# VectorE work of an eight-core hybrid layer kernel put on other engines, with idle matmuls and a new written order

## The chip, the cores and the metric

The kernel runs on the 8 cores of one Trainium2 chip. Each core takes one of the eight sequences (512 tokens of 128 features) through the whole block; the cores exchange nothing. The metric is the device time of the slowest core in microseconds (us). Engines are named as the profile names them: PE is TensorE, DVE is VectorE, ACT is ScalarE, POOL is GpSimd, SP is the queue of SyncE, which issues transfers.

## The reference

Four residual steps on x (8, 512, 128), all in float32:

```
x = x + deltanet(layernorm(x))     # 8 heads of 16, two decays a head, gates, then its own layer norm
x = x + layernorm(x) @ sign(weight).T
x = x + attention(layernorm(x))    # 16 heads of 8, rotary angles, causal softmax, projection
x = x + layernorm(x) @ sign(weight).T

# deltanet, a step of its scan for token t, head h, decay j:
S = S * beta_eff[j] + g_t * outer(k_t, v_t)
z = z * beta_eff[j] + g_t * k_t
y_t = sum_j softmax(mix_t)[j] * (q_t . S[j]) / (q_t . z[j] + 1e-6)
# beta_eff = min(sigmoid(beta_t) * r_h, 0.9999); q and k are elu(.) + 1
```

## The kernel before

A core's 512 tokens are four tiles (c = 0 to 3) of 128. The scan works in blocks of 64 tokens, two a tile, with decays as exponentials of differences of summed logarithms.

**Front.** x, constants and weights are loaded. Tokens are normed (`norm`), turned by PE (`front`), and multiplied with the gate, value, query and key weights (`project`, `features`). DVE and ACT make the logarithms of the decays from the gates (`gate`), PE sums them with a triangle, and DVE splits the sums into three bfloat16 parts, `lpart`. Beside that DVE builds constants (`setup_scan`) and prepares the later weights (`setup`).

**Scan.** For each tile and half of the heads `exponents` fills a bank of PSUM with the exponents of a block's decays: a matmul of the masks `own` with `xe` (each head's copy of `lpart`, written by `decay_rows`: DVE makes tile 0's, POOL those of tiles 1 to 3) and one of `lown` with `hotm`. ACT takes their exponential (`dec`), DVE multiplies it with the products of keys and queries (`am`), PE multiplies with the values (`within`, `by_token`, `across`), and seven states go through `update`, `advance` and POOL's `spreads`. `outputs` divides by the denominator (`ytmp`) and adds the two decays (`ytok`).

**Middle.** `mid(c)`, for each tile in turn: `ytok` is turned, copied, multiplied with `wout`; `hres`, a norm, `x1`, a norm, the sign product, `x2`, a norm, `x2n`, then queries, keys and their rotated copies in one bank of PSUM. DVE adds the bias and multiplies by the angles in four instructions (`roped_qk`), adds the halves (`qkf`), and splits the result into three bfloat16 parts: on DVE for tiles 0 and 3, on ACT and POOL for 1 and 2. DVE adds the value bias (`va`).

**Exchange.** SP writes the parts of a tile to DRAM, six transfers, waits until all have landed, and reads them back in another shape: one transfer for the queries (`qs`, 288 KB), three for the keys (`ks`, 96 KB each).

**Attention.** For each tile `maxima` (scores for the row maximum, reduced by DVE), `maxima_rows` (the maxima as two bfloat16 parts, `mparts`, turned by PE), `attn` (scores with the maximum taken off inside the product, and ACT's exponential), `values`, and `end` with projection, residual, norm, sign product and the output transfer. A tile's keys serve the later tiles.

The order on each engine is written out by hand: `interleave` takes one step of a stage for each letter of `PE_ORDER`, `ACT_ORDER`, `DVE_ORDER` and `POOL_ORDER` (m, o, w, z are `mid` of tiles 0 to 3; x, t, a, v, e the parts of attention; c, g, k, u, d, s, y, q those of front and scan). An engine runs its steps in just that order and waits at semaphores.

## Time and profile before

| | us |
|---|---|
| median of 3 runs | 127.12 (125.86 to 127.22) |
| the profiled execution's own time | 126.87 |
| its span on the slowest core (core 3) | 124.7 |
| spans of the eight cores | 120.0 to 124.7 |
| mean granted clock of PE on core 3 | 0.919 |

| engine, core 3 | busy us | share of the span |
|---|---|---|
| PE | 95.1 | 76% |
| DVE | 86.1 | 69% |
| ACT | 62.3 | 50% |
| PE weight loads | 62.9 | 50% |
| POOL | 32.9 | 26% |

The span lies between the first and the last instruction of a core; the time of an execution is 2.2 us longer. A granted clock of 1.00 is 2.4 GHz, 0.50 is 1.2 GHz. Moments are counted in us from the start of the span. A start plus a duration gives an instruction's end; a row that holds several instructions gives the time from the first's start to the last's end.

### The profile page before, as it was taken

The page shows a single profiled execution, that of the slowest core. Times are in us where ns is not written, and L with a number is a line of the kernel's source. Part 1 is how long each engine was busy: PE and PEld are TensorE (multiplying, and loading weights), DVE is VectorE, ACT ScalarE, POOL GpSimd, SP SyncE. Part 2 cuts the span into 40 slices and gives each one's busy share as a digit, 9 for nine tenths or more (in the row PEclk, how much of TensorE's full clock was granted, in tenths as well). Part 3 has the DMA queues.
Part 4 walks back from the last instruction along what each step waited for, and adds up shares of the span by engine and source line. Part 5 has one row for each costly group of instructions (what it writes and reads, how often), then busy time and mean ns, then how long its engine had stood idle before and what let it go on. Part 6 is the DMA issues. An engine that isn't in the chain of part 4 may idle for free.

```text
span 124.4 us, 3599 instructions; the slowest of 8 cores (120.0 to 124.7 us)
## 1 busy us (share of the span) xinstructions
PE 93.9 (75%) x1100; PEld 63.0 (51%) x1104; DVE 87.0 (70%) x279; ACT 62.1 (50%) x143; POOL 33.3 (27%) x69
## 2 busy tenths in 40 slices
PE   0039958587689569686599899878989999999642
PEld 0029525124455336454456557655557777868421
DVE  4595979939755987987579597869883998702321
ACT  4020469147328335144227839725487648899110
POOL 7500003666634454273450530002000030001101
PEclk9999996579859999999779999999999999999955
DMA  2976988100000000023515014320610000000000
GB/s 52 189 273 160 212 171 148 28 0 8 0 0 5 3 3 0 16 53 120 130 38 162 20 44 109 86 45 21 166 55 0 5 13 13 0 5 0 21 0 21
DMA packets 7147, 7.45 MB, mean 60 GB/s; under 512 B 4058, under 2 KB 5466, under 8 KB 7130
## 3 DMA queue, kind: packets, MB, share of 16 engines
q1 hardware_dynamic: 7130, 7.23, 24.6%
q8 instruction: 9, 0.15, 0.5%
q14 instruction: 8, 0.07, 0.2%
HBM read 4.87 MB, written 1.05 MB: 48 GB/s over the span
## 4 chain that ended last, share of the span: by engine, by line
PE 44%; DVE 14%; DMA 14%; issue 14%; ACT 6%; SPq 4%; POOL 2%; DVEq 1%; ACTq 0%; POOLq 0%
DMA ks<-scratch 8%; PE ps L1006 6%; PE ps L990 4%; PE ps L957 4%; PE ps L740 3%; DMA scratch<-parts 3%; DMA x<-x 3%; PE ps L953 3%; PE ps L985 3%; PE ps L809 2%; SPq L506 1%; PE ps L870 1%; PE ps L829 1%; PE ps L777 1%; DVE vg L1294 1%
## 5 line engine op out<-in xcount | busy, mean ns | idle before, releaser
L1396 DVE TENSOR_REDUCE mrow<-ps 128x1 f32<-128x384 f32 (+3 forms) x44 | 26.6, 635 | 6.5 <-PE ps L957 6.2
L714 ACT ACTIVATE probs_ring<-ps 128x512 f32<-128x512 f32 (+1 forms) x44 | 22.8, 562 | 8.6 <-PE ps L990 8.3
L566 POOL TENSOR_TENSOR lnv<-mv,eps 128x1 f32<-128x1 f32 x12 | 2.5, 207 | 52.0 <-DVE mv L1059 52.0
L957 PE MATMUL ps<-ks,qs 128*128 128x128 bf16 (+3 forms) x64 | 15.8, 310 | 0.0
L990 PE MATMUL ps<-qs,ks 128*128 128x128 bf16 x160 | 15.8, 219 | 0.0
L953 PE MATMUL ps<-cbf 128*128 128x128 bf16 (+2 forms) x44 | 11.1, 253 | 3.2 <-DMA ks<-scratch 1.9
L1006 PE MATMUL ps<-probs_ring,va 128*32 128x128 f32 x320 | 11.7, 276 | 0.6 <-ACT probs_ring L714 0.3
L990 PEld LDWEIGHTS ps<-qs,ks 128*128 128x128 bf16 x160 | 11.2, 97 | 1.2
L985 PE MATMUL ps<-cbf 128*128 128x128 bf16 (+2 forms) x44 | 10.7, 242 | 0.7 <-ACT qs L702 0.2
L702 ACT ACTIVATE qs<-ps 32x512 bf16<-32x512 f32 x16 | 8.9, 585 | 4.0 <-PE ps L967 3.9
L466 POOL TENSOR_TENSOR xe<-lpart,hot 96x1024 bf16<-96x1024 bf16 x3 | 5.9, 1974 | 18.4 <-DVE xe L466 15.8
L1006 PEld LDWEIGHTS ps<-probs_ring,va 128*32 128x32 f32 x320 | 8.0, 109 | 2.5 <-issue 2.1
L953 PEld LDWEIGHTS ps<-cbf 128*128 128x128 bf16 x44 | 4.3, 97 | 7.7 <-issue 6.8
L546 POOL TENSOR_TENSOR spread<-state,cst 128x144 f32<-128x144 f32 x14 | 5.9, 443 | 7.3 <-DVE state L1188 5.6
L568 POOL TENSOR_TENSOR rstd<-lnv,minus_half 128x1 f32<-128x1 f32 x12 | 6.6, 551 | 1.7
L613 ACT ACTIVATE dec<-ps 128x512 f32<-128x512 f32 x8 | 4.6, 593 | 4.3 <-PE ps L765 4.3
L1163 DVE TENSOR_TENSOR am<-dec,ps 128x512 f32<-128x512 f32 x8 | 5.2, 676 | 2.2 <-PE ps L777 2.0
L957 PEld LDWEIGHTS ps<-ks,qs 128*128 128x128 bf16 x64 | 6.2, 102 | 1.0 <-issue 0.6
L684 ACT ACTIVATE midT<-ps 128x128 f32<-128x128 f32 x12 | 3.3, 276 | 6.7 <-PE ps L914 3.1
L838 PE MATMUL ps<-cst,xn 128*128 128x128 f32 x4 | 1.2, 446 | 7.1 <-DVE xn L1153 7.1
L985 PEld LDWEIGHTS ps<-cbf 128*128 128x128 bf16 x44 | 4.3, 98 | 4.1 <-issue 3.2
L809 PE MATMUL ps<-am,vg 128*32 128x128 f32 x128 | 5.4, 313 | 1.0 <-DVE am L1163 1.0
(180 smaller groups left out, 198.3 us busy)
## 6 DMA issues: line engine op xcount, KB each, us to landing
qs<-scratch SPq DMA_DIRECT2D x4, 288.0 KB
ks<-scratch SPq DMA_DIRECT2D x12, 96.0 KB
qs<-zeros SPq DMA_DIRECT2D x1, 896.0 KB
scratch<-parts SPq DMA_DIRECT2D x24, 32.0 KB
cs<-rope SPq DMA_DIRECT2D x2, 256.0 KB
ks<-head_rows SPq DMA_DIRECT2D x1, 512.0 KB
w<-weights SPq DMA_DIRECT2D x1, 384.0 KB, 4.9
ks<-zeros SPq DMA_DIRECT2D x1, 384.0 KB
```

What stands on the lines that cost most here:

```text
L466: engine.tensor_tensor(xe[rows, c % 2, :, :], lpart[rows, c, :].unsqueeze(1).broadcast_to([PARTS * QUAD, HJ, LB]), hot[rows, :].unsqueeze( ...
L546: ins = pool.tensor_tensor(spread[:, n % SLOTS, j, :, :].rearrange("p (g i) e -> p g i e", i=2), state[:, n % PAIRS, j, :].rearrange("p (i ...
L568: pool.tensor_tensor(rstd[:, c, n:n + 1], lnv[:, c, n:n + 1], minus_half[:, :], ALU.pow).then_inc(rstd_ready[c], 1)
L702: act.activation(qs[K_MAX:, c, 4 * g:4 * g + 4, :], maxima_row(c, g // 2).unsqueeze(1).broadcast_to([QUAD, 4, P]), ACT.Copy).then_inc(mt_r ...
L714: act.activation(probs(c, n * m, m), ps[:, score_bank(c, n), 0:m * (c + 1) * P].rearrange("p (m n) -> p m n", m=m), ACT.Exp, scale=SCALE). ...
L809: mm = pe.matmul(o[:, :, LB * q:LB * q + LB], v_columns(c, q, 4 * g + i), am[:, c % 2, 4 * g + i, :, :], start=True, stop=True, skip_group ...
L953: pe.matmul(o[:, :, c * P:], ident_bf, future_qk.unsqueeze(1).broadcast_to([P, m, P]), start=True, stop=False, skip_group_check=True)
L957: mm = pe.matmul(o[:, i, :].rearrange("p (c k) -> p c k", k=P), qs[:, c, h, :], ks[:, 0:c + 1, h, :], start=False, stop=True, skip_group_c ...
L985: pe.matmul(o[:, :, c, :], ident_bf, future_kq.unsqueeze(1).broadcast_to([P, m, P]), start=True, stop=False, skip_group_check=True)
L990: mm = pe.matmul(o[:, i, kt, :], ks[:, kt, h, :], qs[:, c, h, :], start=False, stop=True, skip_group_check=True)
L1006: mm = pe.matmul(ps[q:q + QUAD, bank, (g // 2) * P:(g // 2 + 1) * P], va_columns(kt, g, i), probs(c, 4 * g + i, 1)[:, 0, kt * P:(kt + 1) * P],
L1396: dve.tensor_reduce(mrow[:, c, h:h + m], ps[:, bank, 0:m * width].rearrange("p (m k) -> p m k", m=m), AX.X, ALU.max).then_inc(max_done, 1)
```

## The change

- **Exponents.** `decay_rows`, `xe`, `own` and `hot` are gone. A constant of 16 masks, `ownh`, is built once by DVE, and `exponents` multiplies `lpart` itself with one mask for each head and decay: eight matmuls of 64 columns in the place of one of 512.
- **Row vectors.** The vectors arrive as one row (`vrow`), and PE spreads them over the partitions by a product with ones. The gates' bias is laid into PSUM ahead of the gate product, the bias of queries and keys (`brow`) ahead of their products, the value bias (`vperm`) ahead of the values. The rotary step is then one DVE instruction of 512 elements, and ACT copies the values to `va` in one.
- **Moved from DVE.** To POOL: `mparts`, the product of `qp` with the queries (`before_block`), the swapped weights `wrot`. To ACT: four more head masks `qM`, the norm of `hres` (by a square with a sum), `wout` and `bout` less their means. To PE: the sum over the two decays, which `mid` now takes as four accumulated products of `ytmp` with the identity; `ytok` is gone.
- **Idle matmuls.** `keep_busy`: 24 products of a zeroed tile, 512 columns each, into a bank that is not yet in use, dealt out in `PE_ORDER` as the letter h.
- **Exchange.** Keys are written before queries, each part of the keys has its own semaphore and its own read, and the reads of key parts 0 and 1 are issued ahead of the wait for the queries.
- **Loads.** Constants and vectors are issued by ACT's queue, the rest by SP's.
- **Order.** All four tables are new. One line of each kind stands in the diff.

```diff
+HEATS = 24
...
-    "ncncccccggcgcgggguggugkggkgkkuqqsgpusuqqysysyysmmmyyymymsmqqmomomosoposqomomomoqymyssysymoowwwyoywywywww"
-    "zwzxxzttxxtztwzwzxxzxzxztxtxxxtetezzezexxzxxexxwxxettxxxxxxxxettexxexxexzxexxetxtxxxxxxxtteeeeeeeeeeee"
...
+    "ncnccccgcgccckggcggkgggggkuuqqsugsqqysysysmsmymymyqmmmqsoosoommyomyoymosqqswswwowowywywyxxzxxzzwzwzzzxxx"
+    "xxxxxeezzxxzexxzexxexxexxxxxxexxexxeexexxxxxxexxxxxxxeeeeeeeeeeee"
...
-            engine.tensor_tensor(xe[rows, c % 2, :, :], lpart[rows, c, :].unsqueeze(1).broadcast_to([PARTS * QUAD, HJ, LB]),
-                                 hot[rows, :].unsqueeze(2).broadcast_to([PARTS * QUAD, HJ, LB]),
-                                 ALU.mult).then_inc(xe_ready, 1)
...
-            sp.dma_start(vec[:, V_BOUT:], vectors[V_BOUT:].partition_broadcast(P)).then_inc(weights_in, 16)
...
+                    sp.dma_start(k_parts[c, :, n], parts[:, c, n, 1, :]).then_inc(k_spilled[n], 16)
+                    sp.dma_start(q_parts[c, :, n], parts[:, c, n, 0, :]).then_inc(q_spilled[c], 16)
...
+                    sp.wait_ge(k_spilled[m], 16 * (c + 1))
+                    sp.dma_start(ks[m:K_USED:PARTS, c, :, :].rearrange("p h t -> p (h t)"),
+                                 k_parts[c, :, m].rearrange("d h t -> d (h t)").unsqueeze(1)
+                                 .broadcast_to([DA, PARTS, HA * P])).then_inc(stacked[c], 16)
+
+                key_part(0)
+                key_part(1)
+                sp.wait_ge(q_spilled[c], PARTS * 16)
+                sp.dma_start(qs[0:K_USED, c, :, :].rearrange("p h t -> p (h t)"),
+                             q_parts[c].rearrange("d n h t -> (d n) (h t)").unsqueeze(1)
+                             .broadcast_to([DA * PARTS, PARTS, HA * P])).then_inc(stacked[c], 16)
...
+            pool.memset(heat[:, :].bitcast(F32), 0.0).then_inc(heat_ready, 1)
...
+                    pool.wait_ge(max_done, maxima_before(c, f) + MAX_GROUPS[c])
+                    pool.tensor_copy(mp[:, 0, :], rows).then_inc(max_step, 1)
+                    yield
+                    pool.wait_ge(max_step, 2 * c + f + 1)
+                    pool.tensor_tensor(mp[:, 1, :], rows, mp[:, 0, :], ALU.subtract).then_inc(mparts_ready, 1)
...
+                    pool.wait_ge(pdec_ready, cp + 1)
+                    pool.tensor_tensor(qp[:, cp, :, :, :], qp[:, cp, :, :, :],
+                                       qT[:, cp * 2 * P:(cp + 1) * 2 * P].rearrange("p (k t) -> p k t", k=2)
+                                       .unsqueeze(2).broadcast_to([P, 2, J, P]), ALU.mult).then_inc(qp_ready, 1)
...
+                pool.tensor_copy(swapped[:, :, 0, :], plain[:, :, 1, :])
+                yield
+                pool.tensor_copy(swapped[:, :, 1, :], plain[:, :, 0, :]).then_inc(wrot_ready, 1)
...
+            act.dma_start(vrow[:, :], vectors.unsqueeze(0)).then_inc(vectors_in, 16)
+            act.dma_start(cst[:, :], consts).then_inc(consts_in, 16)
+            act.dma_start(cbf[:, :], consts_bf).then_inc(masks_in, 16)
...
+                        act.activation(squares[:, :], hres[:, c, :], ACT.Square, accum_out=lnv[:, c, 0:1]).then_inc(rstd_ready[c], 1)
+                        act.wait_ge(rstd_ready[c], 1)
+                        act.activation(lnv[:, c, 1:2], lnv[:, c, 0:1], ACT.Ln, bias=eps[:, 0:1], scale=1.0 / D).then_inc(rstd_ready[c], 1)
+                        act.wait_ge(rstd_ready[c], 2)
+                        act.activation(rstd[:, c, 1:2], lnv[:, c, 1:2], ACT.Exp, scale=-0.5).then_inc(rstd_ready[c], 1)
...
+                act.activation(va_pairs[:, c, :, 0:3:2, 0:DA],
+                               quarter(mid_bank(c), 0).rearrange("p (n k e) -> p n k e", k=2, e=DA),
+                               ACT.Copy).then_inc(va_ready[c], 1)
...
+                pe.matmul(ps[:, BK_SU, 0:C * N_GATES], ones[:, :],
+                          vrow[:, V_GATES:V_GATES + N_GATES].unsqueeze(1).broadcast_to([1, C, N_GATES]),
+                          start=True, stop=False, skip_group_check=True)
+                pe.matmul(ps[:, BK_SET, 0:3 * D], ones[:, :], vrow[:, V_BOUT:V_BOUT + 3 * D], start=True, stop=True)
+                pe.matmul(ps[:, BK_SET, 3 * D:4 * D], ones[:, :], vrow[:, V_PROJ:V_PROJ + D],
+                          start=True, stop=True).then_inc(vec_ps, 1)
...
+            def keep_busy(_):
+                for n in range(HEATS):
+                    yield
+                    if n == 0:
+                        pe.wait_ge(heat_ready, 1)
+                    pe.matmul(ps[:, BK_MID[1], :], heat[:, 0:P], heat[:, :], start=True, stop=True)
...
-                pe.matmul(ps[:, BK_E[n], :], own[:, :], xe[:, c % 2, 8 * n:8 * n + 8, :],
+                pe.matmul(ps[:, BK_E[n], :], lown[:, c, :, :].rearrange("p q t -> p (q t)"), hotm[:, 8 * n:8 * n + 8, :],
                           start=True, stop=False, skip_group_check=True)
-                pe.matmul(ps[:, BK_E[n], :], lown[:, c, :, :].rearrange("p q t -> p (q t)"), hotm[:, 8 * n:8 * n + 8, :],
-                          start=False, stop=True, skip_group_check=True).then_inc(e_ps, 1)
+                for i in range(8):
+                    mm = pe.matmul(ps[:, BK_E[n], LB * i:LB * i + LB], ownh[:, 8 * n + i, :], lpart[:, c, :],
+                                   start=False, stop=(i == 7), skip_group_check=True)
+                mm.then_inc(e_ps, 1)
...
-                pe.transpose(quarter(bank, 0), ytok[:, c, :], ident).then_inc(turned[c], 1)
+                yj = ytmp[:, c % 2, :, :].rearrange("p (g j i) e -> p g j (i e)", g=2, j=J)
+                for j in range(J):
+                    for g in range(2):
+                        mm = pe.matmul(ps[LB * g:LB * g + LB, bank, 0:P], yj[:, g, j, :], ident, start=(j == 0), stop=(j == J - 1),
+                                       skip_group_check=True, tile_position=(0, LB * g))
...
+                pe.matmul(ps[:, bank, :], brow[:, :], bsel[:, :].unsqueeze(2).broadcast_to([PARTS * 4, 4, P]),
+                          start=True, stop=False, skip_group_check=True)
...
+                pe.matmul(quarter(bank, 0), ones[:, :], vperm[:, :], start=True, stop=False, skip_group_check=True)
+                by_pair = wqkv[:, 2 * D:3 * D].rearrange("p (g k i e) -> p g i k e", g=2, k=2, i=4)
+                for g in range(2):
+                    mm = pe.matmul(quarter(bank, 0)[:, g * D // 2:(g + 1) * D // 2], midT[:, c, :], by_pair[:, g],
+                                   start=False, stop=True, skip_group_check=True)
...
+                    dve.tensor_scalar(ownh[used, :, LB * q:LB * q + LB],
+                                      hsum[used, :].unsqueeze(2).broadcast_to([PARTS * QUAD, HJ, LB]),
+                                      rowm[used, q:q + 1], None, ALU.mult)
...
-                dve.tensor_tensor(ytok[:, c, :].rearrange("p (g n) -> p g n", g=2), yj[:, :, 0, :],
-                                  yj[:, :, 1, :], ALU.add).then_inc(y_ready, 1)
...
-                        ins = dve.scalar_tensor_tensor(roped_qk[:, c % 2, n, r, :], quarter(bank, 2 * n + r), bcol[:, n, r:r + 1],
-                                                       cs[:, r, c * P:(c + 1) * P], ALU.add, ALU.mult)
-                ins.then_inc(made[c], 1)
+                dve.wait_ge(tables_in, 32)
+                dve.tensor_tensor(roped_qk[:, c % 2, :, :, :], ps[:, bank, :].rearrange("p (n r t) -> p n r t", n=2, r=2),
+                                  cs[:, :, c * P:(c + 1) * P].unsqueeze(1).broadcast_to([P, 2, 2, P]),
+                                  ALU.mult).then_inc(made[c], 1)
...
```

PE at the start of the program, before (`ps` is PSUM; after the arrow the operands; "x" counts instructions in a row):

```order
L838 MATMUL ps<-cst,xn 128x128 x4
L740 MATMUL ps<-w,xnT 128x40 x4
L740 MATMUL ps<-w,xnT 128x128 x4
L870 MATMUL ps<-xnT,w 128x512
L849 MATMUL ps<-tri_l,alogm 96x64 x4
```

And now, on the same engine and at the same place:

```order
L845 MATMUL ps<-heat 128x512 x4
L833 MATMUL ps<-vrow,ones 128x160
L836 MATMUL ps<-vrow,ones 128x384
L837 MATMUL ps<-vrow,ones 128x128
L845 MATMUL ps<-heat 128x512 x5
L957 MATMUL ps<-cst,xn 128x128 x4
L845 MATMUL ps<-heat 128x512 x5
L964 MATMUL ps<-w,xnT 128x40 x4
L849 MATMUL ps<-w,xnT 128x128 x4
L992 MATMUL ps<-xnT,w 128x512
L994 MATMUL ps<-xnT,w 128x512
L845 MATMUL ps<-heat 128x512 x5
```

Nine idle products and the three that spread the vectors stand ahead of the first real one, five more ahead of the gates, and both of the query and key products ahead of the sums of the decays (the old L849), which come only after another five.

POOL after its memsets, where the scan begins, before:

```order
L466 TENSOR_TENSOR xe<-lpart,hot 96x1024
L534 TENSOR_TENSOR xb<-x,vec 128x512
L466 TENSOR_TENSOR xe<-lpart,hot 96x1024 x2
L546 TENSOR_TENSOR spread<-state,cst 128x144 x2
L538 TENSOR_TENSOR xnb<-xn,vec 128x512
L546 TENSOR_TENSOR spread<-state,cst 128x144 x4
L577 TENSOR_TENSOR hg<-hres,vec 128x128
```

And now:

```order
L552 TENSOR_TENSOR xb<-x,vec 128x512
L630 CAST bpart<-brest 128x4
L617 TENSOR_TENSOR qp<-qp,qT 128x512
L650 COPY vperm<-vrow 1x8x8 x2
L564 TENSOR_TENSOR spread<-state,cst 128x144 x2
L640 COPY wrot<-w 128x2x64
L633 TENSOR_TENSOR bpart<-brest,bpart 128x4
L642 COPY wrot<-w 128x2x64
L617 TENSOR_TENSOR qp<-qp,qT 128x512
L564 TENSOR_TENSOR spread<-state,cst 128x144 x2
L556 TENSOR_TENSOR xnb<-xn,vec 128x512
```

The three `xe` of POOL are gone; two `qp`, two `wrot` and three small pieces now stand around the first spreads and ahead of `xnb`, which `hres` of tile 0 waits for.

SP in the exchange of a tile now:

```order
L507 DMA scratch<-parts 8x16x128
L508 DMA scratch<-parts 8x16x128
L513 DMA ks<-scratch 24x1x2048 x2
L520 DMA qs<-scratch 72x1x2048
L513 DMA ks<-scratch 24x1x2048
```

Two of the three key reads moved ahead of the query read; one stays behind it.

## Rows read from the trace of the kernel before

**Rows 1.** The page: PE's granted clock in 40 slices; the chain that ended last, by engine.

```profile
PEclk9999995557999999999657999999999999999995
...
PE 34%; DMA 20%; DVE 15%; issue 12%; SPq 11%; ACT 3%; POOL 2%; DVEq 1%; POOLq 1%; ACTq 0%
```

**Rows 2.** Windows: start:end, length, busy of PE, weight loads, DVE, ACT, POOL, PEclk, DMA share, GB/s.

```profile
23.47:27.43 3.96, 3.96 (x9) 0.93 (x10) 1.65 (x6) 1.65 (x4) 2.21 (x2) 0.50 0.43 78
27.43:51.11 23.68, 19.87 (x299) 11.93 (x303) 19.59 (x64) 11.07 (x27) 11.27 (x22) 0.96 0.02 4
51.11:61.11 10.00, 5.86 (x66) 4.16 (x55) 7.48 (x32) 3.31 (x10) 5.11 (x13) 0.95 0.39 93
61.11:116.76 55.65, 50.67 (x688) 36.38 (x688) 37.89 (x106) 36.14 (x78) 6.80 (x17) 0.95 0.18 44
...
60.00:65.00 5.00, 3.94 (x23) 2.29 (x21) 3.44 (x11) 1.07 (x4) 1.57 (x4) 0.52 0.29 86
```

**Rows 3.** Timeline of the front: start, us, engine, line, op, tiles, [idle before, releaser].

```profile
12.64 1.91 PE L870 MATMUL ps<-xnT,w 128*128 128x512 f32 x2
14.06 0.52 DVE L1247 TENSOR_SCALAR alogm<-bneg 64x192 f32<-64x192 f32 x2
15.99 1.08 PE L872 MATMUL ps<-xnT,w 128*128 128x512 f32 x2
18.18 0.41 DVE L1272 TENSOR_TENSOR lpart<-lres,lpart 32x256 bf16<-32x256 f32 x1
19.19 1.21 DVE L466 TENSOR_TENSOR xe<-lpart,hot 96x1024 bf16<-96x1024 bf16 x1
20.32 0.18 DVE L1294 COPY vg<-gsig 64x32 f32<-64x32 f32 x1
20.67 1.89 POOL L466 TENSOR_TENSOR xe<-lpart,hot 96x1024 bf16<-96x1024 bf16 x1 [15.67 <-DVE xe L466]
21.10 1.52 DVE L1294 COPY vg<-gsig 64x32 f32<-64x32 f32 x1
25.27 1.98 PE L777 MATMUL ps<-qM,kT 128*64 128x512 f32 x4
```

**Rows 4.** Timeline of the middle, tile 0, same columns.

```profile
37.09 0.29 DVE L1329 TENSOR_TENSOR hres<-ps,xnb 128x128 f32<-128x128 f32 x1 [1.34 <-PE ps L911]
46.95 1.13 DVE L1357 SCALAR_TENSOR_TENSOR roped_qk<-ps,bcol,cs 128x128 f32<-128x128 f32 x4 [0.18 <-PE ps L925]
50.75 0.36 DVE L442 TENSOR_TENSOR parts<-roped_qk,parts 128x256 bf16<-128x256 f32 x1
```

**Rows 5.** Timeline of SP's queue, exchange of tile 0; waits of PE from 61 to 117.

```profile
55.58 1.50 SPq L506 DMA_DIRECT2D ks<-scratch  x3
...
PE ps L953 <- DMA ks<-scratch: 3.5, 3, 1.9
```

**Rows 6.** Groups by form, DVE and POOL: busy us, mean ns of one, idle before.

```profile
L534 POOL TENSOR_TENSOR xb<-x,vec 128x512 f32<-128x512 f32 x1 | 1.3, 1262 | 0.0
L1319 DVE TENSOR_TENSOR qp<-qp,qT 128x512 f32<-128x512 f32 x2 | 1.4, 684 | 0.0
L1094 DVE CAST hotm<-hsum 96x1024 bf16<-96x1024 f32 x1 | 0.7, 682 | 0.0
L568 POOL TENSOR_TENSOR rstd<-lnv,minus_half 128x1 f32<-128x1 f32 x12 | 6.6, 549 | 1.7
```

**Rows 7.** Chain of waits in order of time: start, us, what.

```profile
28.82 0.43 PE ps L763
...
36.27 0.21 PE ps L763
...
36.70 0.23 PE ps L911 x2
...
56.65 3.86 DMA ks<-scratch
...
107.08 0.22 PE ps L990 x4
```

More of the change, by code:

```diff
@@ L43 @@
 N_W = W_PROJ + D
+VEC_BOUT, VEC_LNG, VEC_LNB, VEC_PROJ = 0, D, 2 * D, 3 * D
 V_GATES = 0
@@ L150, in hybrid_block @@
         sel = sb("sel", [PARTS * QUAD, NQ, J, D], BF16)
-        own = sb("own", [P, P], BF16)
-        hot = sb("hot", [P, HJ], BF16)
+        ownh = sb("ownh", [P, HJ, P], BF16)
         hotm = sb("hotm", [P, HJ, LB], BF16)
         epsc = sb("epsc", [P, 1])
+        heat = sb("heat", [P, 512], BF16)
         x0 = sb("x0", [P, C, D])
@@ L195, in hybrid_block @@
         rec = sb("rec", [P, HJ])
-        ytmp = sb("ytmp", [P, HJ, DH])
-        ytok = sb("ytok", [P, C, D])
+        ytmp = sb("ytmp", [P, 2, HJ, DH])
         hres = sb("hres", [P, C, D])
@@ L587, in mid, with maxima_rows @@
                     residue(pool, c, n)
-            interleave(POOL_ORDER, n=over(norm, 0), d=over(rows, 0), s=over(spreads, 0), **mid_rows(mid), e=over(end, *range(C)))
+            def maxima_rows(c):
+                for f in range(2):
+                    mp = mparts[:, c, f, 0:MAX_PARTS * HH].rearrange("p (n h) -> p n h", n=MAX_PARTS)
+                    rows = mrow[:, c, f * HH:(f + 1) * HH]
+                    yield
[4 more added lines that the diff above has]
+                    pool.tensor_tensor(mp[:, 1, :], rows, mp[:, 0, :], ALU.subtract).then_inc(mparts_ready, 1)
@@ L841, in front @@
                 pe.wait_ge(xnt_scan, 1)
-                pe.wait_ge(front_in, 32)
+                pe.wait_ge(front_in, 16)
                 pe.wait_ge(cleared, 5)
-                project(xnT, w[:, W_GATES:W_GATES + N_GATES], BK_Y[0], N_GATES).then_inc(gates_ps, 1)
+                for c in range(C):
+                    mm = pe.matmul(ps[:, BK_SU, c * N_GATES:(c + 1) * N_GATES], xnT[:, c * P:(c + 1) * P],
+                                   w[:, W_GATES:W_GATES + N_GATES], start=False, stop=True, skip_group_check=True)
+                mm.then_inc(gates_ps, 1)
                 yield
@@ L1030, in end @@
                 pe.matmul(quarter(bank, 3), xkT[:, c, :], sgn[:, :], start=True, stop=True).then_inc(ffn_attn, 1)
-            interleave(PE_ORDER, u=over(setup, 0), f=over(front, 0), k=over(features, 0), d=over(decays, 0), s=over(states, 0),
+            interleave(PE_ORDER, h=over(keep_busy, 0), b=over(spread_vectors, 0), u=over(setup, 0), f=over(front, 0), k=over(features, 0), d=over(decays, 0), s=over(states, 0),
                        y=over(outputs, *range(C)), **mid_rows(mid), x=over(maxima, *range(C)), t=over(maxima_rows, *range(C)),
@@ L1330, in mid @@
                 yield
-                dve.wait_ge(made[c], HRES_MADE)
-                yield from norm_stats(s, hres[:, c, :], c, 1)
-                yield
-                dve.wait_ge(rstd_ready[c], 2 * 1)
+                dve.wait_ge(rstd_ready[c], roots(1))
                 dve.wait_ge(hg_ready[c], 1)
@@ L1442, in _ @@
             interleave(DVE_ORDER, n=over(norm, 0), c=over(setup_scan, 0), u=over(setup, 0), g=over(gate, 0), k=over(features, 0),
-                       p=over(before_block, 0), q=over(products, 0), s=over(states, 0), y=over(outputs, *range(C)), **mid_rows(mid),
-                       x=over(maxima, *range(C)), t=over(maxima_rows, *range(C)), e=over(end, *range(C)))
+                       q=over(products, 0), s=over(states, 0), y=over(outputs, *range(C)), **mid_rows(mid),
+                       x=over(maxima, *range(C)), e=over(end, *range(C)))
 def _alibi_slopes():
```

313 lines of the change are left out of this document (166 added, 147 removed).

## The prediction

> **What bounds the kernel now.** I read the page first: PE's granted clock falls to 1.2 GHz twice, early and in the middle, and the chain that ended last lies on PE for only 34%, on transfers and SP's queue for 31%, on DVE for 15% [rows 1]. No engine bounds the whole; so I cut the span at four landmarks and read the windows [rows 2]: the first exponents at 23.47, the first `am` at 27.43, the last part of tile 0 at 51.11, the first maxima at 61.11, the last values at 116.76. Up to 27.43 the chain is DVE's set-up and the logarithms; in 23.47:27.43 PE works without a gap at 1.2 GHz. From 27.43 to 51.11 PE (19.87 of 23.68 us) and DVE (19.59) are both nearly full and hand to each other. From 51.11 to 61.11 the kernel waits for the exchange. After it PE is busy 50.67 of 55.65 us: this stage is PE's, less 3.5 us in which PE waits for keys [rows 5]. The tail is a latency chain that the change leaves as it is.
>
> **The change, part by part.** The sum is made against the profiled execution, 126.87 us (span 124.70 and 2.17 around it), 0.25 under the median of 127.12.
>
> *Front, to the first exponents.* Gone: DVE's `xe`, 1.21 us, and a clash: the copy L1294 takes 0.18 us alone and 1.52 us beside POOL's `xe` of 1.89 [rows 3]. That is 1.21 + 1.34 = 2.55 us. `own`, `hot` and the `xe` corners go too, about as much as the new corners and `bneg` cost, so nothing. New: `ownh`, two instructions of 1024 elements each, like `hotm` (682 ns [rows 6]) at best, and at worst twice it if they run one element at a time; I take 0.72 each, as the written order puts them ahead of `alogm`: 1.4 us. The query features stand there too (0.7), but leave the place in which they stood inside the `lpart` chain. Removed bias and broadcast loads let the gate chain start about 1 us earlier. Net: `alogm` ends 1.3 later than 14.58, `lpart` 1.1 later than 18.59 [rows 3], and the four `vg` instructions now take 1.5 us: first exponents near 21.4, **2.1 us** earlier.
>
> The idle matmuls: a 512-column bfloat16 matmul takes 0.43 us at 1.2 GHz and 0.21 at 2.4 [rows 7]. Nine and the spread (672 float32 columns; L870's 512 took 1.91 at the lower clock, so some 2.3 us) stand before the turn of `xn` at about 6.6, and PE was idle until then in any case: covered, with up to 0.7 us past it. The next five lie beside ACT's copy of `xnT` (0.6 us plus hand-over): covered at 1.1 us if fast, not at 2.1. The five ahead of L849's sums cost nothing while `alogm` is later. What they buy: L870 ran 1.91 us at the lower clock; its twin L872, behind a busy PE, 1.08 [rows 3]. From 19 us the granted clock is low again [rows 1], behind a stretch in which PE had gaps. The Trainium skill (TensorE: Matmul & The Clock Gate, Part 1) says the same: the default is throttled and activity releases it; by that the idle products would pay for themselves.
>
> *First exponents to first `am`.* Before: four exponent matmuls of 0.43 and the products L777, 1.98, all at 1.2 GHz, then `am` [rows 2, 3]. Now the products stand ahead of the exponents, and eight matmuls of 64 columns replace one of 512. Their price: between 27 ns each (half of the next) and 97, a bfloat16 weight load alone; the nearest row is the run of four 128-column pairs in 0.22 us, 55 ns each [rows 7], so 0.44 for eight against 0.21. A step is 0.65 us, then ACT's 0.6 and two hand-overs: `am` 1.4 us after 21.4, at 22.8 in the place of 27.43. That is **4.6 us** so far, 2.5 of them here. Over the other six steps PE pays 6 x 0.23 = 1.4 us, in gaps.
>
> *Middle, tile 0.* DVE loses `ytok` (0.28 to 0.47, four times), the statistics of `hres`, four `qM` and two `qp` of 684 ns, `wrot` (1.2) and the value biases; the rotary step falls from 1.13 us [rows 4] to one product of 512 elements, 0.68 (as 684 ns [rows 6]). But the order of events is a chain, and each piece taken off it comes back elsewhere: `ytok` 0.4 and a hand-over against four float32 products (L911, one of them, is 0.22 [rows 7]: 0.45 if the two column halves overlap, 0.9 if not); the statistics against ACT's square; `qp` as 1.26 us on POOL (the price of L534 [rows 6]) instead of 0.68. And POOL now has `qp`, two `wrot` (0.6 each, half of L534) and `qp` again ahead of `xnb`. Walking the order with these durations: state 1 at 26.7, spread at 27.8, `ytmp` at 30.4, PE's turn to 31.3, `xnb` at 32.6, `hres` at 32.4 to 32.6 (before 37.09 [rows 4]), `x1` 34.1, `x2` 36.2, its rstd 38.0, then tile 1's `x1` in front of the rotary step at 41.2 (before 46.95), last part at 45.6 (before 51.11). The stretch is 22.8 us instead of 23.68: **0.9**.
>
> *Exchange.* SP issued three key reads in 1.50 us after the queries' [rows 5], and the last read took 3.86 us to land [rows 7]. Now one read is behind the queries', so 1.0 us of issue is off the path, and 192 of 576 KB have left earlier. A third of 3.86 would be 1.3 more; three spills that are longer to issue and more strided rows take from it. Between 0.5 and 2.3 I take **1.1**: first maxima at 45.6 + 8.9 = 54.5.
>
> *Attention.* Of the 3.5 us of waits for keys, those of tiles 2 and 3 (2.5) shrink, as each exchange is shorter and DVE, less 2.6 us of `mparts` and 1.4 of `va`, reaches their rotary steps sooner; I take 2.7 with PE's small gaps. PE adds for tiles 2 and 3 the bias (0.21 each), `vperm` (0.22 each) and the wider turn (0.25 to 0.7 each): 1.3. **1.4** net. ACT gets a copy for `va` (0.3) and stays under 36.14 + 1.5 of 55.65 [rows 2].
>
> Sum: 4.6 + 0.9 + 1.1 + 1.4 = 8.0; 126.87 - 8.0 = **118.9 us**.
>
> **The rivals.**
> *The idle matmuls do not raise the clock* (this change's promise unkept). All 24 then take 0.43, 10.2 us of PE, and reach the real work: gates 2.1 us late, sums 5.8 us late, first exponents at 26.3 and `am` at 28.0, 0.6 later than before. 126.87 + 0.6 - 0.9 - 1.1 - 1.4 = 124.1. For it: PE's clock stayed low in 23.47:27.43 though PE was busy without a gap [rows 2]. Against it: L872.
> *The clock stays low in the attention's start.* It did in 60:65, at 0.52 [rows 2], behind the wait for keys; the change leaves that wait and makes DVE's share of it smaller. If the low stretch is 6 us longer, half is lost: 121.9.
> *Slower: POOL becomes the bound.* Its queue is in order. In 27.43:51.11 it was busy 11.27 us [rows 2]; with `qp`, `wrot` and the biases less one `xe` it is 14. If every long piece (xb, two `qp`, `xnb`, two `wrot`: 6.3 us) both blocks the queue and stretches DVE beside it, as L1294 was stretched [rows 3], the middle is 6.3 us longer than forecast; and the first four pairs of `mparts`, queued behind roots (549 ns) and `xk`, hold PE 0.9 us each, 3.6: 118.9 + 9.9 = 128.8. It decides once POOL has no idle time between 24 and 47. Against it: only two of those pieces have a waiter on the chain. The Trainium skill (GPSIMD Engine Reference, section 1) states the rule that speaks for it: POOL shares its SBUF interfaces with VectorE, which contends in its two-port modes or with two SBUF inputs. The clash at 21.10 agrees, and by that rule `qp` on POOL would cost DVE what it saves.
> *More than forecast.* PE's idle time in 61.11:116.76, 4.98 us [rows 2], goes altogether (2.3 beyond the 2.7) and the clock stays at 2.4 GHz in the window 60:65 and just after (3 us): 113.6.
>
> **How the numbers follow.** Forecast 0.55, with a range of its own from 116.5 to 121.5 by the bounds above (`ownh` 1.4 more, small matmuls at 97 ns 2.7 more in part, exchange 0.6 less or 1.2 more). Idle matmuls without effect 0.12, low clock 0.13, POOL 0.07, more than forecast 0.13. The range 114.5 to 124.3 takes in the first three and half of the last. A change of under 1% (1.3 us) can't be told from none. Faster by over 1% are all but POOL's case and a part of the first rival's: 0.90; within 1% 0.04; slower 0.06.
>
> **What would show it.** First exponents at 21 to 22 with PE's clock at 2.4 GHz there; `am` near 22.8; `ownh` at 0.7 each; no DVE copy stretched by POOL before it; tile 0's rotary step near 41 and one instruction of 0.68; first maxima near 54.5; PE's wait for keys of tiles 2 and 3 under 1 us together. The prediction is wrong if the sums of the decays start later than 17, if POOL has no gaps in the middle, or if PE waits for keys as long as before.

## The result, and the profile after

The changed kernel takes 121.27 us (median of four runs, 121.05 to 122.33) against 127.15 (125.86 to 127.22): a ratio of 0.956, 95% interval 0.948 to 0.963, so it is 3.7 to 5.2% faster. Ratios leave out executions in which some cores ran clearly longer at a lower clock, so here and below they can differ a little from the quotient of the two medians. The profiled execution takes 121.05 us, 119.2 of them the span of core 6, its slowest. The page (granted clock in 40 slices of 3 us, then the chain by engine), which answers to [rows 1]:

```profile
PEclk9999995579999999999999999999999999999965
...
PE 64%; issue 9%; DVE 9%; ACT 5%; SPq 5%; DMA 3%; POOL 2%; DVEq 0%; ACTq 0%; POOLq 0%
```

On this core the low clock in the middle is gone, the early one is not, and the chain has gone over to PE (34 to 64%) from transfers and SP's queue (31 to 8%). The windows between the landmarks of [rows 2], core 6, same columns:

```profile
25.32:26.74 1.42, 1.42 (x28) 1.11 (x26) 0.00 (x0) 0.69 (x2) 0.00 (x0) 1.00 0.04 12
26.74:49.43 22.69, 20.68 (x340) 14.21 (x338) 16.00 (x50) 14.41 (x40) 12.13 (x26) 1.00 0.02 5
49.43:57.91 8.48, 6.92 (x93) 5.14 (x90) 5.71 (x20) 3.65 (x12) 4.95 (x12) 1.00 0.33 92
57.91:110.74 52.83, 50.28 (x708) 36.48 (x708) 35.38 (x80) 37.15 (x83) 11.13 (x35) 1.00 0.18 49
20.00:25.00 5.00, 5.00 (x15) 2.18 (x14) 4.02 (x14) 2.58 (x6) 0.00 (x0) 0.50 0.31 59
60.00:65.00 5.00, 4.71 (x36) 3.37 (x35) 3.28 (x8) 3.79 (x12) 2.43 (x8) 1.00 0.43 125
```

| | before | after | forecast |
|---|---|---|---|
| first exponents | 23.47 | 25.32 | 21.4 |
| first `am` | 27.43 | 26.74 | 22.8 |
| `am` to the last part of tile 0 | 23.68 | 22.69 | 22.8 |
| last part to the first maxima | 10.00 | 8.48 | 8.9 |
| first maxima to the last values | 55.65 | 52.83 | 54.25 |

The middle came out as forecast, the exchange 0.4 better, the attention 1.4 better, the front 3.9 worse: 0.7 us gained instead of 4.6. The tail behind the last values, which was to stay, grew from 7.9 to 8.4 us. Where the front lost its time stands in its timeline (columns as in [rows 3]):

```profile
5.85 2.31 PE L845 MATMUL ps<-heat 128*128 128x512 bf16 x5
8.01 1.21 PE L957 MATMUL ps<-cst,xn 128*128 128x128 f32 x4
9.02 2.34 PE L845 MATMUL ps<-heat 128*128 128x512 bf16 x5
11.15 1.17 PE L964 MATMUL ps<-w,xnT 128*128 128x40 f32 x8
16.19 1.26 POOL L552 TENSOR_TENSOR xb<-x,vec 128x512 f32<-128x512 f32 x1 [3.81 <-ACT vec L672]
16.27 1.26 DVE L1367 TENSOR_TENSOR gin<-gates,mmax 128x64 f32<-128x64 f32 x1
18.19 0.51 DVE L1378 TENSOR_SCALAR alogm<-bneg 64x192 f32<-64x192 f32 x2
18.96 1.52 PE L971 MATMUL ps<-tri_l,alogm 128*96 128x64 f32 x8 [2.87 <-DVE alogm L1378]
22.51 1.06 PE L845 MATMUL ps<-heat 128*128 128x512 bf16 x2
23.50 1.90 PE L895 MATMUL ps<-qM,kT 128*64 128x512 f32 x4
25.32 0.39 PE L879 MATMUL ps<-hotm,lown 128*128 128x512 bf16 x1
25.55 0.40 PE L882 MATMUL ps<-lpart,ownh 128*128 128x64 bf16 x8
25.78 0.38 PE L879 MATMUL ps<-hotm,lown 128*128 128x512 bf16 x1
```

Three things stand in it. The idle matmuls (L845) hold PE when real work is ready: `xnT` is copied by 9.92, its product starts at 11.15. A DVE product of 64 elements a partition takes 1.26 us beside POOL's `xb`, and ends 0.08 us after it. And PE idles 2.87 us before the sums of the decays, and from there to the exponents works without a gap, at a granted clock of 0.50 from 20 us on. Before, the gates' product started earlier, behind a wait for a load:

```profile
9.09 3.75 PE L740 MATMUL ps<-w,xnT 128*128 128x40 f32 x16 [1.29 <-DMA vec<-vectors]
```

One core is not the program. The same landmarks on all eight cores of each profiled execution, as median and range, with the kernels of the experiments:

| kernel | `alogm` starts | first exponents | last part ends | first maxima | span |
|---|---|---|---|---|---|
| before | 13.90 | 23.39 (22.31 to 24.37) | 51.20 | 61.47 | 123.6 (120.0 to 124.7) |
| after | 17.30 | 22.66 (22.41 to 25.32) | 46.57 | 55.44 | 117.4 (116.8 to 119.2) |
| after, in another execution | 17.24 | 22.64 (22.44 to 23.19) | 46.18 | 55.30 | 117.1 (115.8 to 122.1) |
| no idle matmuls | 19.24 | 25.26 (23.59 to 26.54) | 49.43 | 58.21 | 120.6 (118.3 to 121.3) |
| `xb` later | 16.53 | 21.88 (21.28 to 23.35) | 45.66 | 54.29 | 116.8 (116.0 to 118.8) |
| `xb` later, gap filled | 16.62 | 21.95 (21.27 to 22.90) | 45.85 | 54.47 | 116.4 (115.2 to 117.7) |

On the median core first `am` went from 27.21 to 24.12, 3.1 us, not 0.7. Six cores of the changed kernel reach their exponents at 22.4 to 23.0, cores 3 and 6 at 25.2 and 25.3, and the time is that of the slowest. The windows 15 to 20 and 20 to 25 us on core 0:

```profile
15.00:20.00 5.00, 2.15 (x16) 1.65 (x16) 4.75 (x15) 4.54 (x13) 1.40 (x2) 1.00 0.88 177
20.00:25.00 5.00, 3.86 (x47) 2.22 (x46) 4.30 (x13) 3.31 (x9) 0.00 (x0) 1.00 0.23 46
```

On core 6 the first of the two reads:

```profile
15.00:20.00 5.00, 2.13 (x13) 1.37 (x10) 4.58 (x14) 4.54 (x12) 1.40 (x2) 0.84 0.89 173
```

and the second is shown above, at 0.50: the same instructions, another clock. From `alogm` to the exponents core 0 takes 5.33 us (17.08 to 22.41), core 6 7.13. All eight cores show the stretched product and the idle time of 2.9 us before the sums. In the middle, two other cores (4 and 7) read 0.70 and 0.66 from 55 to 60 us, so there the low clock is not gone from the whole chip.

### The profile page after: what moved, and what is told of

It is laid out like the page before. It is cut to its first block, busy times and chain, and to the rows that moved or that the text cites. A ratio compares the mean times of both kernels' runs of the same rounds, so it can differ in the third digit from the quotient of the medians.

```text
span 119.2 us, 3881 instructions; the slowest of 8 cores (116.8 to 119.2 us)
## 1 busy us (share of the span) xinstructions
PE 103.2 (87%) x1239; PEld 69.3 (58%) x1239; DVE 76.6 (64%) x218; ACT 67.4 (57%) x163; POOL 35.1 (29%) x94
## 2 busy tenths in 40 slices
DMA packets 6720, 7.14 MB, mean 60 GB/s; under 512 B 3755, under 2 KB 5163, under 8 KB 6700
## 3 DMA queue, kind: packets, MB, share of 16 engines
HBM read 4.53 MB, written 1.05 MB: 47 GB/s over the span
## 4 chain that ended last, share of the span: by engine, by line
PE 64%; issue 9%; DVE 9%; ACT 5%; SPq 5%; DMA 3%; POOL 2%; DVEq 0%; ACTq 0%; POOLq 0%
PE ps L1148 9%; PE ps L1131 7%; PE ps L1098 7%; PE ps L845 6%; PE ps L1126 4%; PE ps L1094 4%; DMA ks<-scratch 3%; PE ps L895 2%; SPq L507 1%; SPq L508 1%; DVE mrow L1500 1%; PE ps L1166 1%; PE ps L971 1%; DVE kd L1310 1%; PE ps L859 1%
## 5 line engine op out<-in xcount | busy, mean ns | idle before, releaser
L807 ACT ACTIVATE probs_ring<-ps 128x512 f32<-128x512 f32 (+1 forms) x44 | 22.7, 564 | 6.9 <-PE ps L1131 6.7
L1131 PE MATMUL ps<-qs,ks 128*128 128x128 bf16 x160 | 15.3, 219 | 0.0
L1098 PE MATMUL ps<-ks,qs 128*128 128x128 bf16 (+3 forms) x64 | 15.1, 298 | 0.0
L845 PE MATMUL ps<-heat 128*128 128x512 bf16 x24 | 9.8, 546 | 1.5 <-POOL heat L531 1.5
L479 ACT ACTIVATE qM<-qT,cst 128x256 f32<-128x256 f32 x16 | 6.7, 494 | 0.6 <-PE ps L895 0.6
L607 POOL CAST mparts<-mrow 128x8 bf16<-128x8 f32 x8 | 1.5, 190 | 18.5 <-DVE mrow L1500 18.5
```

The costliest lines, as they stand in the source:

```text
L479: ins = engine.activation(qM[:, h, :], tokens, ACT.Copy, scale=headmask[:, h:h + 1])
L807: act.activation(probs(c, n * m, m), ps[:, score_bank(c, n), 0:m * (c + 1) * P].rearrange("p (m n) -> p m n", m=m), ACT.Exp, scale=SCALE). ...
L845: pe.matmul(ps[:, BK_MID[1], :], heat[:, 0:P], heat[:, :], start=True, stop=True)
L1098: mm = pe.matmul(o[:, i, :].rearrange("p (c k) -> p c k", k=P), qs[:, c, h, :], ks[:, 0:c + 1, h, :], start=False, stop=True, skip_group_c ...
L1131: mm = pe.matmul(o[:, i, kt, :], ks[:, kt, h, :], qs[:, c, h, :], start=False, stop=True, skip_group_check=True)
```

## The experiments

**Theory.** The change's gain in the front was lost to three things: idle matmuls in PE's order ahead of work, the clash of `xb` with `gin`, and the low clock behind PE's idle time, which the clash lengthens. **Rival:** the front is set by when the loads land; **second rival:** the end follows attention's other inputs, so a better front is given back.

**No idle matmuls.**

```diff
-HEATS = 24
+HEATS = 0
```

> The changed kernel with none of the 24 idle matmuls. Theory A (they stand in the path and do not pay): PE ran them at 0.43 us each up to 11 us, and two of them, 0.85 us, stand right between the turned keys and the first products; without them the gates start near 10 instead of 11.2 and the first exponents, at 25.3 now, come 0.9 to 1.5 us earlier; total 120.0 to 120.5 against 121.3. Theory B (they hold the clock up in the front and so pay): L992 and L994, the query and key products, go from 1.02 to about 1.9 us each, the exponents run at 1.2 GHz, am comes 1 to 2 us later, total 122 to 123. In between: the clock fell in 20:25 with them too, so both effects cancel within 0.5 us.

Measured: 123.39 us, ratio 0.968 (0.963 to 0.973), against 0.956 (0.948 to 0.963) and, in another set of runs, 0.959 (0.952 to 0.965) with them. So they pay, 0.9 to 1.2 points (the intervals touch or overlap, but every landmark of the median core in the table above is later without them), though they also cost. PE's timeline of the slowest core:

```profile
9.87 1.90 PE L964 MATMUL ps<-w,xnT 128*128 128x40 f32 x8 [1.05 <-ACT xnT L690]
11.56 2.06 PE L849 MATMUL ps<-w,xnT 128*128 128x128 f32 x8
13.41 1.89 PE L992 MATMUL ps<-xnT,w 128*128 128x512 f32 x2
20.11 1.51 PE L971 MATMUL ps<-tri_l,alogm 128*96 128x64 f32 x8 [3.96 <-DVE alogm L1378]
```

The gates start 1.3 us earlier than with them (9.87 for 11.15), but everything up to 15 us takes nearly twice as long (L849 2.06 for 1.14 us, L992 1.89 for 1.02), and `alogm` is 1.9 us later on the median core, first `am` 2.6.

**The constants' load first in SyncE's queue.**

```diff
 sp.dma_start(x0[:, :, :], ...)
+sp.dma_start(cst[:, :], consts).then_inc(consts_in, 16)
...
-act.dma_start(cst[:, :], consts).then_inc(consts_in, 16)
```

> The changed kernel with one transfer put back: the constants are issued by SP behind x, ahead of the weights, as before; vectors and masks stay with ACT. Theory: the normed tokens come 1.4 us later than before (7.52 against 6.09) because ACT's and DVE's first steps wait for the constants, which now land at 6.7 and not at 5.2; with this, xn starts at 6.1 to 6.6, the sums of decays and the first exponents come up to 1.4 us earlier, total 119.9 to 120.5. Rival: the front is set by DVE's constants and PE's queue, so the normed tokens come earlier and wait: total within 0.4 of 121.3.

Measured: 121.57 us, 0.952 (0.946 to 0.958). `xn` comes a little earlier (median 6.54 for 6.58, at most 7.14 for 7.67), first exponents 22.75 for 22.66. No gain: on all eight cores of this kernel the transposes of `xn` start at 7.95 to 7.97, whenever `xn` is there, since PE is at its idle matmuls until then.

**POOL's `xb` after `alogm`'s neighbours.**

```diff
 pool.wait_ge(vec_ready, 1)
+pool.wait_ge(qk_ready, 2)
```

> The changed kernel, in which POOL's xb waits until both feature rows are made. Theory (the clash of POOL with DVE costs the front): DVE's small L1367 takes 0.21 us instead of 1.26, the sums of the decays start 1.0 us earlier (17.9 for 18.96), the first exponents 1.0 earlier, total 120.2 to 120.6. Rival: the clash only moves to another DVE instruction with two operands in SBUF, or PE's queue takes the time: total within 0.4 of 121.3.

Measured: 120.29 us, 0.943 (0.937 to 0.948). The slowest core:

```profile
16.49 0.22 DVE L1368 TENSOR_TENSOR gin<-gates,mmax 128x64 f32<-128x64 f32 x1
17.35 0.52 DVE L1379 TENSOR_SCALAR alogm<-bneg 64x192 f32<-64x192 f32 x2
18.13 1.14 PE L972 MATMUL ps<-tri_l,alogm 128*96 128x64 f32 x8 [1.82 <-DVE alogm L1379]
18.92 1.27 POOL L553 TENSOR_TENSOR xb<-x,vec 128x512 f32<-128x512 f32 x1 [4.73 <-DVE kT L1416]
23.35 0.38 PE L880 MATMUL ps<-hotm,lown 128*128 128x512 bf16 x1
```

`gin` is back at 0.22 us, PE's idle time before the sums falls from 2.87 to 1.82, and no core shows 0.50 from 20 to 25 us any more. That is hardly chance: in the four profiled executions that have the idle matmuls and the long wait (the changed kernel twice, the constants first, `qp` later) 6 of 32 cores read 0.50 there, in the seven with `xb` later none of 56. First `am` is at 24.75 for 26.74 on the slowest core and at 23.29 for 24.12 on the median core. On the median core 1.1 us of it are left at the first maxima (54.29 for 55.44) and 0.7 at the span's end.

**`qp` on POOL after `kd`.**

```diff
 pool.wait_ge(pdec_ready, cp + 1)
+if cp == 0:
+    pool.wait_ge(kd_ready, 1)
```

> The changed kernel, in which POOL's first qp waits for DVE's first kd. Theory: kd takes 0.42 us instead of 1.45, the first update and the first state come 1.0 us earlier, and the middle with them: total 120.2 to 120.8. Rival: qp ends 0.5 later and the across product waits for it, so the middle does not move: total within 0.4 of 121.3.

Measured: 121.13 us, 0.948 (0.942 to 0.955). The changed kernel's rows, then this one's:

```profile
27.84 1.28 POOL L617 TENSOR_TENSOR qp<-qp,qT 128x512 f32<-128x512 f32 x1 [10.25 <-ACT bend L749]
27.95 1.45 DVE L1310 TENSOR_TENSOR kd<-ktok,dec 128x256 f32<-128x256 f32 x1
```

```profile
27.95 0.42 DVE L1312 TENSOR_TENSOR kd<-ktok,dec 128x256 f32<-128x256 f32 x1
28.51 1.28 POOL L619 TENSOR_TENSOR qp<-qp,qT 128x512 f32<-128x512 f32 x1 [11.00 <-DVE kd L1312]
```

A second clash of the same kind, 0.42 us stretched to 1.45, on four of the eight cores of the changed kernel (3, 4, 6, 7). On the other four the two start together, and it is `qp` that gets longer; core 0:

```profile
25.06 1.57 POOL L617 TENSOR_TENSOR qp<-qp,qT 128x512 f32<-128x512 f32 x1 [8.58 <-ACT bend L749]
25.07 0.42 DVE L1310 TENSOR_TENSOR kd<-ktok,dec 128x256 f32<-128x256 f32 x1
```

From first `am` to the last part it takes 22.7 us on the first four, 22.1 on the others, and 22.3 on all eight with `qp` later, since `qp` then meets DVE's `mixw` (0.93 us for 0.21). So the clash costs 0.6 us where it occurs, and this edit takes back 0.4; the time's interval overlaps that of the changed kernel, so at the end a gain isn't shown.

**The exchange alone**, in the kernel before: the changed `k_spilled`/`q_spilled` order and the single query read (lines 500 to 523 of the changed kernel), nothing else.

> The kernel before with the changed exchange alone: every part spilled keys first, each key part brought back as soon as its own spill has landed, the query rows brought back by one transfer instead of three. Theory A, that the exchange's shorter row of issues is what moved the first maxima nearer to the last part: from the last part's end to the first maxima 8.5 us as in the changed kernel, against 10.0, so 1.5 us off the end and, since the low clock at 60 to 67 us of the kernel before followed TensorE's waits for keys, up to 1.5 us more if that stretch goes too: 124.1 to 125.7 us, ratio 0.975 to 0.988. Theory B, that the exchange is bound by the landing of its last transfer (3.5 to 3.9 us, the same in both): within 0.3% of the kernel before, and the changed kernel's gain there came from elsewhere.

Measured: 124.84 us, 0.991 (0.985 to 0.996): 0.5 to 1.9 us of 126.42. It lies between the two theories, and neither's figure held. From the last part to the first maxima it is 9.1 to 9.3 us on all eight cores, against 9.3 to 10.5 before and 8.4 to 9.5 in the changed kernel. PE no longer waits for keys of later tiles (0 to 0.4 us on every core, before 0.2 to 2.5), but the clock is still low in its window:

```profile
60.00:65.00 5.00, 4.22 (x22) 2.69 (x22) 3.23 (x12) 0.96 (x3) 2.60 (x7) 0.66 0.34 91
```

So this part gives about 1.2 us, and it does not by itself bring the clock back in the attention's start.

**All loads in one queue** (with `xb` later): `x`, constants, row of vectors, output weights, masks, other weights, all from SyncE.

> The changed kernel with POOL's constants moved after alogm, as in the run before it, and with all loads on SyncE's queue again, in the order x, constants, row of vectors, output weights, masks, other weights. Theory A, that two queues loading at once delay x and the constants: statistics of x back at 4.1 us and xn at 6.1 to 6.3 (7.5 to 7.75 with two queues), the first exponents 1.2 to 1.5 us earlier than with the constants moved alone (23.35), at about 22; the end 0 to 1.2 us earlier, 119.1 to 120.3 us. Theory B, that more idle matmuls or the constants' size set it: xn stays at 7 or later, and the time within 0.3% of 120.3.

Measured: 121.83 us, 0.971 (0.964 to 0.977): slower than with `xb` later alone. `xn` is earlier, 6.37 on the median core for 6.78, but:

```profile
5.29 0.87 PE L834 MATMUL ps<-vrow,ones 1*128 1x160 f32 x2 [1.91 <-DMA vrow<-vectors]
6.39 1.12 DVE L1292 TENSOR_SCALAR xn<-x,mv,rstd 128x128 f32<-128x128 f32 x4 [0.16 <-ACT rstd L668]
9.90 1.06 PE L958 MATMUL ps<-cst,xn 128*128 128x128 f32 x4
```

The row of vectors now lands later, its spread and the five idle matmuls behind it are in order ahead of the transposes, and these start at 8.9 to 10.5 instead of 8.0. What theory A said of `xn` nearly held (6.1 to 6.3), what it said of the exponents (23.33 on the median core, not 22) and of the end didn't.

**The gap before the keys filled** (with `xb` later).

```diff
 pe.wait_ge(dec_ready, 2 * C)
+for _ in range(6):
+    pe.matmul(ps[:, max_bank(c, f, n), :], heat[:, 0:P], heat[:, :], start=True, stop=True)
+pe.wait_ge(stacked[c], (1 + PARTS) * 16)
```

> The changed kernel with POOL's constants moved after alogm, and six idle matmuls between TensorE's last product of the middle and its first product on the keys, in the gap in which it waits for them (1.6 us in the run with the constants moved). Theory A, that the clock falls to 1.2 GHz at 56 us because TensorE idles in that gap: granted clock 1.0 from 50 to 65 us, the first eight matmuls on keys 0.38 us each instead of 0.6, and 1.0 to 1.8 us off the time of 120.3: 118.5 to 119.3 us. Theory B, that the clock falls for what ran earlier than the gap: clock 0.6 to 0.7 from 55 to 60 us again, and 120.0 to 120.8 us.

Measured: 118.56 us, 0.945 (0.940 to 0.950). Its ratio is no better than the 0.943 of `xb` later, from other runs of the kernel before, so the pair was run again side by side, below.

**Together**: `xb` later, `qp` later, one queue, gap filled.

> All that undid a loss put together: constants after alogm, POOL's first product after kd, all loads in one queue, six idle matmuls in the gap before the keys. If the gains add up to the end: first exponents about 22 us, the last part of tile 0 at 45.0 to 45.6, the first maxima at 53.5 to 54.2, and 117.0 to 118.5 us, ratio 0.92 to 0.93. If attention is bound by other work that is not ready earlier: the first maxima as said, but 118.5 to 120 us.

Measured: 119.98 us, 0.956 (0.949 to 0.963). Worse than the gap filled alone, as the one queue predicts: first exponents 23.77 on the median core for 21.95.

**The changed kernel, `xb` later, and `xb` later with the gap filled, side by side.**

> The changed kernel itself, unedited, for a time on the same chip as the three that follow. All theories: 121.3 us, ratio to the kernel before 0.950 to 0.960, and first exponents at 25.3 us.

> The changed kernel with POOL's constants moved after alogm, as before, beside the changed kernel on the same chip. Theory A, that what the front gains (2.0 us at the first am) is partly lost to a low clock after the longer wait for keys: 1.0 to 1.6 us below the changed kernel, with the clock at 0.6 to 0.9 in a stretch of 55 to 60 us on most cores. Theory B, that attention ends when its other inputs allow, whatever the front does: within 0.4 us of the changed kernel.

> The constants moved and six idle matmuls in TensorE's wait for the first keys, beside the same without them on the same chip. Theory A, the low clock after the wait costs what its matmuls show (eight groups at 0.63 instead of 0.39 us and one of 1.12 instead of 0.66, overlapped, about 1.5 us of TensorE's time): 0.8 to 1.8 us below the kernel without them. Theory B, TensorE catches up later in any case: within 0.4 us.

Measured, in this order: 123.55 us, ratio 0.959 (0.952 to 0.965); 122.11, 0.950 (0.944 to 0.955); 120.62, 0.939 (0.933 to 0.944), with the kernel before at 128.01. The steps give about 1.2 and 1.4 us, as A says both times. For the first the intervals overlap, so it rests on the gain showing in both sets of runs; the second, absent against the earlier runs, rests on this pair and on the traces. The expected 25.3 us for the changed kernel's first exponents missed: they come at 22.4 to 23.2 on all eight cores, so the late cores come and go between executions: the first one of this kernel, and those with the constants first and with `qp` later, have two each at 25.1 to 25.4, this one has none. Window 55 to 60 us on core 0, without and with the six matmuls:

```profile
55.00:60.00 5.00, 5.00 (x32) 3.39 (x30) 2.23 (x4) 1.22 (x5) 0.81 (x3) 0.50 0.30 68
```

```profile
55.00:60.00 5.00, 5.00 (x41) 3.29 (x39) 2.99 (x9) 1.57 (x5) 3.04 (x7) 1.00 0.33 93
```

And PE on the slowest core of each (core 3 without, core 0 with):

```profile
57.02 0.58 PE L1095 MATMUL ps<-cbf 128*128 128x512 bf16 x1 [2.39 <-DMA ks<-scratch]
57.40 0.63 PE L1099 MATMUL ps<-ks,qs 128*128 128x128 bf16 x4
58.81 1.12 PE L1038 MATMUL ps<-cst,ytmp 128*64 128x128 f32 x8
```

```profile
56.29 1.46 PE L1090 MATMUL ps<-heat 128*128 128x512 bf16 x6
57.80 0.39 PE L1102 MATMUL ps<-ks,qs 128*128 128x128 bf16 x4
58.56 0.66 PE L1038 MATMUL ps<-cst,ytmp 128*64 128x128 f32 x8
```

Without them all eight cores are at 0.50 to 0.73 in that window, with them all at 1.00. From the first maxima to the span's end the median core takes 63.2 us without and 61.7 with. Here part of the earlier front's gain was going. In both pairs the low clock within 5 us of the first maxima stands on two of eight cores of the changed kernel and on all eight with `xb` later. A longer idle time of PE ahead of them does not explain it: that is 1.14 and 1.15 us on the median core in the first pair, 1.66 and 2.10 in the second, and cores 0 and 1 of the changed kernel wait 2.0 us and stay at 1.00. Why the earlier wait is followed by the low clock is not shown; that filling it removes the low clock is, on all 32 cores of the four profiled executions that fill it. The last kernel beats both: 0.939 against 0.959 is another 2.1%.

**The gap filled, and the loads with fewer idle matmuls**: constants and masks from SyncE, the row of vectors alone from ScalarE, two instead of five idle matmuls ahead of the transposes.

> The last kernel with the constants and the masks loaded by SyncE's queue (only the row of vectors by ScalarE's), and three of the five idle matmuls between the spread of the vectors and the first transposes left out, so that TensorE is free at 6.5 us. Theory A, that the first loads set xn and xn sets the front: xn at 6.3 to 6.8 (7.5 to 7.8), first exponents at 20.9 to 21.4, first am 22.3 to 22.8, and 0.8 to 1.5 us below the last kernel. Theory B, that fewer idle matmuls there let the clock fall in the front: the granted clock below 0.9 somewhere from 5 to 25 us, and no gain.

Measured: 121.37 us, 0.943 (0.938 to 0.949), beside 0.939: no gain. On core 2 the front does what A says:

```profile
6.68 1.11 DVE L1295 TENSOR_SCALAR xn<-x,mv,rstd 128x128 f32<-128x128 f32 x4 [0.17 <-ACT rstd L668]
7.17 1.21 PE L958 MATMUL ps<-cst,xn 128*128 128x128 f32 x4 [0.29 <-DVE xn L1295]
8.18 2.01 PE L846 MATMUL ps<-heat 128*128 128x512 bf16 x5
10.03 0.98 PE L965 MATMUL ps<-w,xnT 128*128 128x40 f32 x8
23.77 1.45 DVE L1314 TENSOR_TENSOR kd<-ktok,dec 128x256 f32<-128x256 f32 x1
```

On the median core the transposes start at 7.13 for 8.00, the gates at 10.18 for 10.94 (the next five idle matmuls still stand ahead of them), the first exponents at 21.83 for 22.55. The front gained its 0.7 us, and the end did not. The traces show where some of it went. `kd` is stretched to 1.45 us on all eight cores here (the last line above) and on one of eight in the kernel beside it, so first `am` to the last part takes 22.6 us for 22.1; and PE waits 1.7 us for the keys of later tiles, for 0.8. This profiled execution, at 122.92 us, was longer than the median, and cores 0 and 6 read 0.84 and 0.72 from 15 to 20 us, so how much B adds stays open.

## Why the prediction was right and wrong

The range and the sign held; the time came 2.4 us over the 118.9. That the sum came so near is partly luck: on the profiled cores a front that missed by 3.9 us was made up for by an attention that gave 1.4 and an exchange that gave 0.4 more than forecast, and that attention gain is mostly the choice of the cores compared. By its own steps:

- **The front, 4.6 us forecast, 0.7 measured** on the slowest cores compared (3.1 on the median core): this step failed. `ownh` cost 1.41 us for two, as taken. The first term that failed is *"lets the gate chain start about 1 us earlier"*: the gates' product started at 11.15 against 9.09 before. The 1.29 us of waiting for a load that it had in mind did go. But of "covered, with up to 0.7 us past it" and "covered at 1.1 us if fast, not at 2.1" the bad ends came true or were passed: nine idle matmuls and the spread ran to 8.0, and the next five took 2.34 us. Gate start missed by 3.1, of which 0.2 came back by the chain to `alogm` (7.04 us long against 4.97 before, 2.1 longer where 2.3 was forecast, though 1.05 of it is the clash).
- **No DVE instruction stretched by POOL** was forecast for this stretch; the removed clash of [rows 3] came back as two others, 1.05 and 1.03 us, `gin` with `xb` and `kd` with `qp`. The rival of POOL had the mechanism, and named these pieces, but priced it only in the middle and as a matter of POOL's load. POOL's load didn't decide (it was busy 12.1 of the 22.7 us from the first `am` to the last part, where the prediction had 14); a few instructions side by side did. The Trainium skill (GPSIMD Engine Reference, section 1) names two SBUF inputs as a case of contention: both stretched products have two, and the trace agrees. The stretched copy of [rows 3] has one, and no run here shows which case it is.
- **First exponents at 2.4 GHz**: they are (0.39 us each), and exponents to `am` took 1.42 against the 1.4 forecast. The term for the small products was too high all the same: eight take 0.23 us (25.55 to 25.78), near the lower bound of 27 ns each, where 0.44 was taken, so the 1.4 us that PE was to pay for them over the other six steps is about 0.1. But the sums, `kT`'s turn and the products ahead of them ran at 1.2 GHz on two cores of eight in this execution: 7.13 us from `alogm` to the exponents for 5.33, where 6.0 was forecast. 3.1 - 0.2 + 1.1 is the miss of 3.9 to 4.0.
- **My rivals after the result**: that the loads set the front fell (earlier `xn` gave nothing as long as PE stood at idle matmuls, and with fewer of them 0.7 us at the exponents and nothing at the end); that a better front is given back held in part, on the median core 0.5 of the 1.1 us that reach the first maxima, and what took it was the low clock behind the keys.
- **The test named beforehand**, sums of the decays not later than 17, gave the right alarm: 18.96, and 17.6 to 19.0 on the eight cores.
- **Middle**, 0.9 forecast, 0.99 measured (1.4 on the median core); one rotary instruction of 0.69 us. **Exchange**, 1.1 forecast, 1.5 measured (1.3 on the median core), and 1.2 when done alone.
- **Attention**, 1.4 forecast, 2.8 measured on the profiled cores, and there mis-sized for another reason than a term: the core shown of before was the one with the longest wait for keys (3.5 us; the other seven 0.3 to 3.2). On the median core the stretch from the first maxima to the last values went only from 53.7 to 53.5 us. Both terms that were to give did give: PE's waits within it fell from 1.9 to 4.2 us (3.1 on the median core) to 1.6 to 2.3 (2.0), and the clock rose (0.70 to 0.91 in the first 10 us before, 0.83 to 1.00 after). But PE's busy time rose from 50.2 to 51.0 us in spite of the better clock, with 20 more instructions in the stretch (688 and 708 in the windows above), so the added products, 1.3 us by the forecast, took back most of it; how much each part weighs isn't separated. The tail took another 0.4 us on the median core.
- **Idle matmuls**: the rival "do not raise the clock" fell, by the run without them. The rival of the low clock in attention's start fell for the changed kernel (four cores at 1.00, the others at 0.83 to 0.99 in the first 10 us), but it was the right question: with the front faster, all eight fell to 0.83 or 0.84, and part of the gain went there.

## What to carry to other kernels

An idle matmul is an instruction in an in-order queue: put it where the engine would wait in any case, count it at the low clock's duration, and fill the gap just before a stretch that matters, rather than only the program's start. When work goes to POOL, look up what DVE does at that very time, since a short DVE product with two SBUF inputs that starts 0.1 us after POOL's lasts as long as POOL's; and moving it can meet the next such product. When an early stage gets shorter, look at PE's clock behind the next wait for a transfer, even if the wait is no longer than before. Compare stages on all cores, not on the slowest of one execution with the slowest of another.
